# Last attention of a four-head tower: scores as three fp32r passes of split rows, exponents shifted by a constant

## The chip, the cores and the metric

The kernel runs on one core of a Trainium2 chip. The metric is the device time of one execution in microseconds; of the kernel before, three timed executions are known, besides one that the hardware profiler recorded.

## The reference, cut to what matters

An encoder tower (four heads of four layers, each layer a layer norm, an attention and a residual sum) gives `h`, which is normalised; a last attention without weights and a routed expert layer follow. The change touches the line with `_L0_attn_ref`.

```python
def _L0_attn_ref(x):
    raw_weights = jnp.einsum('btk,bsk->bts', x, x)
    weights = jax.nn.softmax(raw_weights, axis=2)
    return jnp.einsum('bts,bsk->btk', weights, x)

h = _L0_tok_ref(...)                       # 16 layers' attentions, then a layer norm
h = h + _L0_attn_ref(_layernorm(h, axis=-1))
h = h + _L0_ffn_ref(_layernorm(h, axis=-1), ...)   # softmax over 16 experts, capacity, expert matmul
```

`x` of the last attention has 4 batches of 512 rows with 128 columns, each row normalised without scale and shift, so that its sum of squares is close to 128. In a softmax any number may be taken off a row's exponents.

## The kernel before, in words

All data stay in the chip's memory. There are `B = 4` batches of `S = 512` rows, cut into `NC = 4` chunks of `P = 128`; the tower is 64 units (layer, head, batch), numbered `u`, and each engine's program is a loop over steps `n` from -4 to 65 in which it works at several units at once: scores of unit `n`, sums of `n - 1`, the output product and the update of the residual of `n - 2` (`update`, L906). Every engine runs its own list in order; semaphores (`wait_ge`, `then_inc`) join them. Nothing else sets the order.

In the tower every product of 128x512 is made of three passes over operands that were split into a high part (a copy rounded to fp32r) and a low part (the difference, in fp32r): L389 to L391 and L401 to L403, and in the expert layer L568 to L570. Where the tower splits the turned rows `z` of a unit, ScalarE writes `zh` (`z_high`) and VectorE `zl` (`z_low`, L896), both from the same bank of PSUM, `XB`.

The last steps, `n = 63` to `65`, hold the last units' sums and updates, and between them on VectorE the work on each batch that ends its tower: `heads_norm(b)` takes the statistics of the sum of the heads, GpSimd turns a variance into a factor (`norm_factors`, L1216; its power is L1222), `encoder_output(b)` normalises (L987), scales (L1010) and shifts (L1011) the rows and takes statistics again, GpSimd makes a second factor, and `attention_rows(b)` writes factor and shift, with which ScalarE makes the rows of the last attention (`normal_rows(b, "y")`, L696).

The last attention of batch `b` then goes like this. TensorE turns the rows into `XB` (`turn_rows`, L438), ScalarE copies them to `zT` (`turned_copy`, L702). For each of four key chunks `kc`, `tail_scores(b, kc)` makes 128 keys by 512 queries in one of two banks: one bf16 pass (L508) that adds minus each query's sum of squares, and an fp32 product of `zT` with itself (L509), which the chip runs as two instructions. The squares come from `attention_square(b)` on VectorE: two small operations and a 128x512 one (L1025). ScalarE takes the exponentials (L724), `tail_values(b, kc)` adds the products with the values (eight instructions for four fp32 matmuls, L497), and VectorE divides and adds the residual in `attended(b)` (L1034 to L1037). `attend(b)` on TensorE weaves these: scores run one chunk ahead of the values, and the first scores of the next batch stand ahead of the last values of this one. `tail_values(b, 0)` waits for the update of the last unit (`b = 0`) or for `attended(b - 1)`.

After `attended(b)` VectorE takes statistics for the expert layer (`attended_norm`), for `b = 0` also ends batch 3's tower (`encoder_output(3)`), writes factors (`experts_input`, `attention_rows(3)`) and splits expert weights (`experts_low`, L970). The routing follows (`logits`, `route`, `choose`, `count_routes`), then ScalarE masks rows by group (`group_rows`, L746), TensorE turns them (`turn_groups`), and 16 rounds of `experts(j)` with `add_experts(j)` and a store end the kernel.

Of the kernel before, what the change touches and what calls it, by code (L numbers as in the profile page):

```python
# [27 lines left out]
F32 = mybir.dt.float32  # L28
F32R = mybir.dt.float32r
BF16 = mybir.dt.bfloat16  # L30
I32 = mybir.dt.int32
U32 = mybir.dt.uint32
ALU = mybir.AluOpType
# [3 lines left out]
P = 128  # L37
B, S = 4, 512
# [48 lines left out]
def tower(nc, ids, times, mask, type_emb, Wq, bq, Wk, bk, Wv, bv, Wo, bo, ln_scale, ln_bias,  # L87
          final_scale, final_bias, switch_w, switch_b, expert_w, expert_b, const, out):
    with ExitStack() as ctx:
        def sb(name, shape, dt=F32):  # L90
            return ctx.enter_context(nc.sbuf_tensor(name, shape, dt))
# [93 lines left out]
        x3_0 = sb("x3_0", [P, NT])  # L185
        factor_of = sb("factor_of", [P, len(NORMS), NC])
        shift_of = sb("shift_of", [P, len(NORMS), NC])
        square = sb("square", [P, B, NC, P], BF16)
        negsq = sb("negsq", [P, NC])
        logit = sb("logit", [P, NT, E])  # L190
        lexp = sb("lexp", [P, NT, E])
        top8 = sb("top8", [P, NT, 8])
# [41 lines left out]

        ew_sub, ew_folded, ew_turned, ew_high, ew_ready = map(sem, "ew_sub ew_folded ew_turned ew_high ew_ready".split())
        shift_ready, rows_normal = sem("shift_ready"), sem("rows_normal")
        summed, square_ready, turned, turned_copied = map(sem, "summed square_ready turned turned_copied".split())
        tail_sc, tail_exp, tail_av, h1_ready, x3_0_ready = map(sem, "tail_sc tail_exp tail_av h1_ready x3_0_ready".split())
        logit_ready, lshift_ready, lexp_ready, routed, cum_ready, group_ready = map(
            sem, "logit_ready lshift_ready lexp_ready routed cum_ready group_ready".split())  # L240
# [31 lines left out]
        def at_least(eng, s, n):  # L272

            if n > 0:
                eng.wait_ge(s, n)
# [49 lines left out]
        def _(pe):  # L325
# [103 lines left out]
            def turn_rows(b, what):  # L429

                i = TURNS.index((b, what))
                if i == 0:
                    pe.wait_ge(ew_ready, 2)
                pe.wait_ge(rows_normal, ROWS.index((b, what)) + 1)
                if i:
                    pe.wait_ge(turned_copied, i)
                for c in range(NC):
                    mm = pe.transpose(XB[:, c * P:(c + 1) * P], val[b][:, c, 0:P] if what == "y" else x3[:, b * NC + c, :], ident)  # L438
                mm.then_inc(turned, 1)
# [61 lines left out]
            def tail_scores(b, kc):  # L501

                if kc == 0:
                    pe.wait_ge(square_ready, b + 1)
                    pe.wait_ge(turned_copied, TURNS.index((b, "y")) + 1)
                if NC * b + kc >= 2:
                    pe.wait_ge(tail_exp, NC * b + kc - 1)
                pe.matmul(SC[kc % 2][:, :], ones[:, :], square[:, b, :, :], start=True, stop=False)  # L508
                pe.matmul(SC[kc % 2][:, :], zT[:, b, kc * P:(kc + 1) * P], zT[:, b, :],  # L509
                          start=False, stop=True).then_inc(tail_sc, 1)  # L510

            def attend(b):
                tail_scores(b, 1)
# [79 lines left out]
        def _(act):  # L593
# [102 lines left out]
                    ins = act.activation(out_, in_, ACT.Identity, scale=factor_of[:, i, c:c + 1], bias=shift_of[:, i, c:c + 1])  # L696
                ins.then_inc(rows_normal, 1)

            def turned_copy(b, i):

                act.wait_ge(turned, i + 1)
                act.copy(zT[:, b, :], XB[:, :]).then_inc(turned_copied, 1)  # L702

            def experts_high(q):
                act.wait_ge(ew_turned, q + 1)
# [8 lines left out]
            for n in STEPS:  # L714
                step(n)
            normal_rows(0, "y")
            turned_copy(0, 0)


            def attention_exps(b):  # L720
                for kc in range(NC):
                    act.wait_ge(tail_sc, NC * b + kc + 1)
                    act.wait_ge(*((tail_av, NC * (b - 1) + kc + 1) if b else (pl_ready, NC * NU)))
                    act.activation(prob[kc][:, :], SC[kc % 2][:, :], ACT.Exp).then_inc(tail_exp, 1)  # L724
                    if b == B - 1 and kc == 1:
                        group_rows(0)
                    if kc == 1 and b < B - 1:
                        normal_rows(b + 1, "y")
                    if kc == 3 and 0 < b < B - 1:
                        normal_rows(b - 1, "x3")  # L730
                    if kc == 2 and b < B - 1:
                        turned_copy(b + 1, TURNS.index((b + 1, "y")))

            def route_exps(b):
                js = slice(b * NC, (b + 1) * NC)
# [18 lines left out]

            attention_exps(0)
            attention_exps(1)
            turned_copy(0, TURNS.index((0, "x3")))
            attention_exps(2)
            route_exps(0)
            turned_copy(1, TURNS.index((1, "x3")))  # L760
            attention_exps(3)
            normal_rows(2, "x3")
            high_rows(0)
            group_rows(1)
            route_exps(1)
            turned_copy(2, TURNS.index((2, "x3")))
            for j in range(NT):
                if j:
                    high_rows(j)
                group_rows(j + 2)  # L770
                if j == 2: normal_rows(3, "x3")
                if j == 3: route_exps(2)
                if j == 4: turned_copy(3, TURNS.index((3, "x3")))
                if j == 7: route_exps(3)

        @block.vector
        def _(dve):
            count = [0]

            def then(ins):  # L780

                count[0] += 1
                ins.then_inc(chain, 1)
                dve.wait_ge(chain, count[0])
# [2 lines left out]
                dve.memset(t[:, :, 0:1], 1.0)  # L787
            dve.memset(half_pi[:, :], float(np.pi / 2))
            dve.memset(half[:, :], -0.5)
            dve.memset(eps_in[:, :], EPS)  # L790
            dve.memset(eps_sum[:, :], H * H * EPS)
            dve.memset(ones[:, :], 1.0)
# [129 lines left out]
            def step(n):  # L922
                nxt, nxt2, nxt3, nxt4, last2 = n + 1, n + 2, n + 3, n + 4, n - 2
                if is_unit(nxt): maxima(nxt, 0)
                if is_unit(nxt): maxima(nxt, 1)
                if pair_of(n, 2) is not None: low_weights(pair_of(n, 2))
                if is_unit(last2): update(last2)
                if n == NU - 1: encoder_output(0)
                if is_unit(nxt): maxima(nxt, 2)
                if is_unit(nxt): maxima(nxt, 3)  # L930
                if has_norm(nxt2): rows_high(nxt2)
                if has_norm(nxt2): z_low(nxt2)
                if n == NU - 2: experts_low(0)
                if n == NU - 1: experts_low(1)
                if is_unit(nxt): t_low(nxt)
                if n < 0: embed(n + B)
                if has_norm(nxt4): z_stats(nxt4)
                if has_norm(nxt2): rows_low(nxt2)
                if has_norm(nxt4): z_moments(nxt4)
                if n == -4:  # L940
                    dve.wait_ge(turns_ready, 1)
                    encode_angles(2)
                    low_weights(0)
                if n == -3:
                    some_keys()
                if n == -2:
                    masks()
                if n == 1:
                    dve.wait_ge(emb_ready, B)
                    dve.memset(x3[:, :, 0:1], 1.0)  # L950
                    for t in val:
                        dve.memset(t[:, :, P:P + 1], 1.0)
                if n == NU - 2:
                    heads_norm(0)
                if n == NU - 1:
                    attention_rows(0)
                    heads_norm(1)
                    attention_square(0)
                    encoder_output(1)
                if n == NU:  # L960
                    attention_rows(1)
                    heads_norm(2)
                    attention_square(1)
                    encoder_output(2)
                if n == NU + 1:
                    heads_norm(3)
# [13 lines left out]
            def factors(b, what):  # L980

                i = NZ + NORMS.index((b, what))
                dve.wait_ge(rstd_ready, i + 1)
                return mv[i % 2][:, :, 0], mv[i % 2][:, :, 1], rstd[i % 2]
# [29 lines left out]
            def attention_rows(b):  # L1014

                mean, _, factor = factors(b, "y")
                shifts(b, "y", mean, factor)

            def attention_square(b):

                _, variance, factor = factors(b, "y")
                then(dve.tensor_tensor(negsq[:, :], variance, factor[:, :], ALU.mult))
                then(dve.scalar_tensor_tensor(out=negsq[:, :], in0=negsq[:, :], scalar=-float(P), in1=factor[:, :],
                                              op0=ALU.mult, op1=ALU.mult))
                dve.tensor_tensor(square[:, b, :, :], ident.unsqueeze(1).to_broadcast([P, NC, P]),  # L1025
                                  negsq[:, :].unsqueeze(2).to_broadcast([P, NC, P]), ALU.mult).then_inc(square_ready, 1)

            for n in STEPS:
                step(n)

            def attended(b):

# [67 lines left out]
            def add_experts(j):  # L1100
# [11 lines left out]
                        then(ins)  # L1112
                ins.then_inc(acc_ready, 1)

            attended(0)
            attention_rows(2)
            attention_square(2)
            attended_norm(0)
            encoder_output(3)
            experts_input(0)  # L1120
            attention_rows(3)
            attention_square(3)
            experts_low(2)
            attended(1)
            attended_norm(1)
            experts_low(3)
            experts_input(1)
            route(0)
            attended(2)
            attended_norm(2)  # L1130
            choose(0)
# [146 lines left out]
```

## Time and profile before

| | us |
|---|---|
| timed executions | 731.78, 732.86, 733.76 (median 732.86) |
| profiled execution, time | 731.37 |
| its span | 729.6 |
| TensorE / VectorE / ScalarE / GpSimd busy | 691.4 / 577.7 / 564.8 / 493.5 |

The span runs from the first to the last recorded instruction; 1.77 us of the profiled execution lie around it. Times in the rows are counted from the start of the span. A matmul's own duration includes the way through the array, which the next matmul overlaps; what a matmul costs in a row of matmuls is the distance from start to start, and that is what the chain of waits shows. TensorE's clock has two levels, 2.4 GHz (granted clock 1.00) and 1.2 GHz (0.50). The last attention takes from about 628 to 671 us of the span, the expert rounds the rest.

### The profile page before, as it was taken

The page shows a single profiled execution, that of the slowest core. Times are in us where ns is not written, and L with a number is a line of the kernel's source. Part 1 is how long each engine was busy: PE and PEld are TensorE (multiplying, and loading weights), DVE is VectorE, ACT ScalarE, POOL GpSimd, SP SyncE. Part 2 cuts the span into 40 slices and gives each one's busy share as a digit, 9 for nine tenths or more (in the row PEclk, how much of TensorE's full clock was granted, in tenths as well). Part 3 has the DMA queues.
Part 4 walks back from the last instruction along what each step waited for, and adds up shares of the span by engine and source line. Part 5 has one row for each costly group of instructions (what it writes and reads, how often), then busy time and mean ns, then how long its engine had stood idle before and what let it go on. Part 6 is the DMA issues. An engine that isn't in the chain of part 4 may idle for free.

```text
span 729.6 us, 12756 instructions
## 1 busy us (share of the span) xinstructions
PE 691.4 (95%) x3703; PEld 560.0 (77%) x3707; DVE 577.7 (79%) x1917; ACT 564.8 (77%) x1107; POOL 493.5 (68%) x643
## 2 busy tenths in 40 slices
PE   3689999999999999999999999999999997699998
PEld 2468888888888888888888888888878785467886
DVE  7875555568888888888888888888888876766896
ACT  2467777689999999999999989899888874357652
POOL 3356776687888888888888887878999977311000
PEclk9999999999999999999999999999999998699999
DMA  6310000000000000000000000000000000000000
GB/s 185 113 59 16 0 16 1 16 1 15 1 16 1 16 1 15 1 15 2 15 1 17 1 15 5 12 8 9 4 12 1 1 1 0 2 0 2 14 23 22
DMA packets 14741, 12.04 MB, mean 17 GB/s; under 512 B 1648, under 2 KB 12464, under 8 KB 14512
## 3 DMA queue, kind: packets, MB, share of 16 engines
q1 hardware_dynamic: 14432, 10.71, 4.8%
q8 instruction: 31, 0.51, 0.3%
q10 hardware_dynamic: 240, 0.52, 0.2%
q14 instruction: 38, 0.31, 0.1%
HBM read 7.02 MB, written 1.05 MB: 11 GB/s over the span
## 4 chain that ended last, share of the span: by engine, by line
PE 80%; POOL 10%; DVE 5%; ACT 2%; issue 2%; DMA 0%; SPq 0%; DVEq 0%; POOLq 0%; ACTq 0%
PE bank L401 7%; PE bank L370 7%; PE bank L391 7%; PE bank L389 7%; PE bank L390 7%; PE bank L403 7%; PE bank L402 7%; PE bank L410 7%; POOL pl L1197 4%; PE bank L350 3%; PE bank L568 2%; PE bank L359 2%; PE bank L569 2%; PE bank L570 2%; PE bank L361 2%
## 5 line engine op out<-in xcount | busy, mean ns | idle before, releaser
L1197 POOL TENSOR_TENSOR pl<-prob,ph 128x512 fp32r<-128x512 f32 x256 | 328.9, 1298 | 64.2 <-ACT ph L658 64.0
L858 DVE CUSTOM_DVE_ANT_0 bank<-bank,key_mask 128x512 f32<-128x512 f32 x256 | 172.3, 714 | 67.4 <-PE bank L370 67.0
L651 ACT ACTIVATE prob<-bank,key_bias 128x512 f32<-128x512 f32 x256 | 175.9, 687 | 63.0 <-PE bank L391 56.5
L658 ACT CAST ph<-prob 128x512 fp32r<-128x512 f32 x256 | 157.2, 615 | 0.0
L401 PE MATMUL bank<-ph,rh 128*128 128x512 f32 x256 | 111.9, 437 | 4.5 <-POOL pl L1197 4.5
L389 PE MATMUL bank<-th,zh 128*128 128x512 f32 x256 | 105.1, 410 | 0.0
L403 PE MATMUL bank<-pl,rh 128*128 128x512 f32 x256 | 101.4, 396 | 0.0
L402 PE MATMUL bank<-ph,rl 128*128 128x512 f32 x256 | 101.0, 394 | 0.0
L391 PE MATMUL bank<-th,zl 128*128 128x512 f32 x256 | 100.9, 394 | 0.0
L390 PE MATMUL bank<-tl,zh 128*128 128x512 f32 x256 | 100.5, 393 | 0.0
L370 PE MATMUL bank<-zh,th 128*128 128x512 f32 x256 | 91.6, 400 | 2.5 <-DVE mcol L858 1.6
L630 ACT ACTIVATE z<-X,shift,rstd 128x127 f32<-128x127 f32 x208 | 85.9, 489 | 7.8 <-POOL shift L1192 7.7
L410 PE MATMUL bank<-wvo,tsum 128*128 128x128 f32 x512 | 68.7, 278 | 4.0 <-DVE h L918 3.3
L410 PEld LDWEIGHTS bank<-wvo,tsum 128*128 128x128 f32 x512 | 65.4, 194 | 8.0 <-issue 4.0
L918 DVE SCALAR_TENSOR_TENSOR X<-bank,rsum,X 128x127 f32<-128x127 f32 x240 | 67.3, 343 | 2.1
L370 PEld LDWEIGHTS bank<-zh,th 128*128 128x128 f32 x256 | 48.7, 191 | 15.7 <-DVE mcol L858 3.4
L893 DVE TENSOR_TENSOR rl<-z,rh 128x512 fp32r<-128x512 f32 x52 | 59.8, 1151 | 0.0
L401 PEld LDWEIGHTS bank<-ph,rh 128*128 128x128 f32 x256 | 48.8, 190 | 11.6 <-POOL pl L1197 6.4
L898 DVE TENSOR_TENSOR zl<-bank,zh 128x512 fp32r<-128x512 f32 x52 | 36.0, 692 | 26.7 <-ACT zh L636 26.7
L403 PEld LDWEIGHTS bank<-pl,rh 128*128 128x128 f32 x256 | 48.5, 189 | 10.6
L391 PEld LDWEIGHTS bank<-th,zl 128*128 128x128 f32 x256 | 48.2, 188 | 10.6
L390 PEld LDWEIGHTS bank<-tl,zh 128*128 128x128 f32 x256 | 48.6, 190 | 8.6
(173 smaller groups left out, 1290.9 us busy)
## 6 DMA issues: line engine op xcount, KB each, us to landing
X<-X SPq DMA_DIRECT2D x4, 768.0 KB, 3.8
zT<-in_mask_BS_i SPq DMA_DIRECT2D x1, 1024.0 KB, 5.0
w_raw<-in_L_tok_Wq SPq DMA_DIRECT2D x16, 64.0 KB
w_raw<-in_L_tok_Wk SPq DMA_DIRECT2D x16, 64.0 KB
w_raw<-in_L_tok_Wv SPq DMA_DIRECT2D x16, 64.0 KB
w_raw<-in_L_tok_Wo SPq DMA_DIRECT2D x16, 64.0 KB
out_h<-acc_out SPq DMA_DIRECT2D x16, 64.0 KB, 1.5
x<-in_x ACTq DMA_DIRECT2D x1, 256.0 KB, 3.5
```

What stands on the lines that cost most here:

```text
L370: pe.matmul(SA[c % 2][:, :], th[u % 2][:, c * P:(c + 1) * P], zh[b][:, :], start=True, stop=True).then_inc(sa_ready, 1)
L389: pe.matmul(o, zh[b][:, ks], th[u % 2][:, :], start=True, stop=False)
L390: pe.matmul(o, zh[b][:, ks], tl[u % 2][:, :], start=False, stop=False)
L391: pe.matmul(o, zl[b][:, ks], th[u % 2][:, :], start=False, stop=True).then_inc(sc_ready, 1)
L401: pe.matmul(TT[:, :], rh[b][:, kc, :], ph[kc][:, :], start=(kc == 0), stop=False)
L402: pe.matmul(TT[:, :], rl[b][:, kc, :], ph[kc][:, :], start=False, stop=False)
L403: pe.matmul(TT[:, :], rh[b][:, kc, :], pl[kc][:, :], start=False, stop=(kc == NC - 1)).then_inc(av_done, 1)
L410: mm = pe.matmul(OT[:, c, :], tsum[:, c * P:(c + 1) * P], wvo[u // B % 2][:, :], start=True, stop=True)
L651: act.activation(prob[kc][:, :], SC[kc % 2][:, :], ACT.Exp, bias=key_bias[:, u % B * NC + kc:u % B * NC + kc + 1]).then_inc(exp_done, 1)
L658: act.copy(ph[kc][:, :], prob[kc][:, :]).then_inc(ph_ready, 1)
L858: dve.tensor_tensor_reduce(out=sa, in0=sa, in1=key_mask[:, u % B, :], scale=1.0, scalar=-3e38, op0=ALU.add, op1=ALU.max, accum_out=mcol[:, ...
L1197: pool.tensor_tensor(pl[kc][:, :], prob[kc][:, :], ph[kc][:, :].bitcast(F32), ALU.subtract).then_inc(pl_ready, 1)
```

## The change

`attention_square`, its tiles and its semaphore go, and with them the bf16 pass. The turned rows of the last attention are split like the tower's: `turned_copy(b, "y")` on ScalarE now writes `zh[b]`, and a new function on VectorE, `turned_low(b)`, writes `zl[b]` from `XB` and adds to a new semaphore `turned_split`. A score is three fp32r passes, high by high, high by low and low by high. The exponent's shift is the constant -64 for every row, given to the exponential as a column of bias (`away`). `tail_scores(b, 0)` waits for `turned_split` instead of for the squares and the copy; `turn_rows` waits for the splits that have to be read from `XB` before it is written again. On VectorE, `turned_low(0)` and `turned_low(1)` stand behind the loop of steps, `attention_rows(2)` moves ahead of `attended(0)`, `turned_low(2)` stands ahead of `attended(1)` and `turned_low(3)` ahead of `attended(2)`.

```diff
@@ turn_rows, TensorE
+                at_least(pe, turned_split, sum(w == "y" for _, w in TURNS[:i]))
@@ tail_scores, TensorE
                 if kc == 0:
-                    pe.wait_ge(square_ready, b + 1)
-                    pe.wait_ge(turned_copied, TURNS.index((b, "y")) + 1)
+                    pe.wait_ge(turned_split, b + 1)
                 if NC * b + kc >= 2:
                     pe.wait_ge(tail_exp, NC * b + kc - 1)
-                pe.matmul(SC[kc % 2][:, :], ones[:, :], square[:, b, :, :], start=True, stop=False)
-                pe.matmul(SC[kc % 2][:, :], zT[:, b, kc * P:(kc + 1) * P], zT[:, b, :],
-                          start=False, stop=True).then_inc(tail_sc, 1)
+                ks = slice(kc * P, (kc + 1) * P)
+                o = SC[kc % 2][:, :]
+                pe.matmul(o, zh[b][:, ks], zh[b][:, :], start=True, stop=False)
+                pe.matmul(o, zh[b][:, ks], zl[b][:, :], start=False, stop=False)
+                pe.matmul(o, zl[b][:, ks], zh[b][:, :], start=False, stop=True).then_inc(tail_sc, 1)
@@ turned_copy, ScalarE
-            def turned_copy(b, i):
-                act.wait_ge(turned, i + 1)
-                act.copy(zT[:, b, :], XB[:, :]).then_inc(turned_copied, 1)
+            def turned_copy(b, what):
+                act.wait_ge(turned, TURNS.index((b, what)) + 1)
+                act.copy(zh[b][:, :] if what == "y" else zT[:, b, :], XB[:, :]).then_inc(turned_copied, 1)
@@ attention_exps, ScalarE
-                    act.activation(prob[kc][:, :], SC[kc % 2][:, :], ACT.Exp).then_inc(tail_exp, 1)
+                    act.activation(prob[kc][:, :], SC[kc % 2][:, :], ACT.Exp, bias=away[:, 0:1]).then_inc(tail_exp, 1)
@@ VectorE, start
+            dve.memset(away[:, :], -P / 2)
@@ VectorE, steps 63 and 64
                     heads_norm(1)
-                    attention_square(0)
                     encoder_output(1)
...
                     heads_norm(2)
-                    attention_square(1)
                     encoder_output(2)
@@ VectorE, functions
-            def attention_square(b):
-                _, variance, factor = factors(b, "y")
-                then(dve.tensor_tensor(negsq[:, :], variance, factor[:, :], ALU.mult))
-                then(dve.scalar_tensor_tensor(out=negsq[:, :], in0=negsq[:, :], scalar=-float(P), in1=factor[:, :],
-                                              op0=ALU.mult, op1=ALU.mult))
-                dve.tensor_tensor(square[:, b, :, :], ident.unsqueeze(1).to_broadcast([P, NC, P]),
-                                  negsq[:, :].unsqueeze(2).to_broadcast([P, NC, P]), ALU.mult).then_inc(square_ready, 1)
+            def turned_low(b):
+                dve.wait_ge(turned_copied, TURNS.index((b, "y")) + 1)
+                dve.tensor_tensor(zl[b][:, :], XB[:, :], zh[b][:, :].bitcast(F32), ALU.subtract).then_inc(turned_split, 1)
@@ VectorE, behind the loop of steps
+            turned_low(0)
+            turned_low(1)
+            attention_rows(2)
             attended(0)
-            attention_rows(2)
-            attention_square(2)
             attended_norm(0)
             encoder_output(3)
             experts_input(0)
             attention_rows(3)
-            attention_square(3)
             experts_low(2)
+            turned_low(2)
             attended(1)
             attended_norm(1)
             experts_low(3)
             experts_input(1)
             route(0)
+            turned_low(3)
             attended(2)
```

## Rows read from the trace of the kernel before

**Rows 1.** The page, chain that ended last: share of the span by engine.
```profile
PE 80%; POOL 10%; DVE 5%; ACT 2%; issue 2%; DMA 0%; SPq 0%; DVEq 0%; POOLq 0%; ACTq 0%
```
**Rows 2.** The chain, 596 to 645 us: start, us, engine, tile, line.
```profile
627.76 1.46 POOL rstd L1222
...
633.30 1.13 DVE h L918 x4
...
634.57 1.13 PE bank L497 x8
635.70 0.22 PE bank L508
635.91 0.86 PE bank L509 x2
...
637.21 0.89 PE bank L497 x8
```
**Rows 3.** TensorE in short stretches: length, busy (count), granted clock, DMA share, GB/s.
```profile
615.85:615.95 0.10, 0.10 (x1) 0.97 0.00 0
...
633.00:633.10 0.10, 0.10 (x2) 0.94 0.00 0
...
728.50:728.75 0.25, 0.00 (x0) 0.67 0.64 183
```
**Rows 4.** TensorE in order of time: start, us, line, operation [idle before, releaser].
```profile
613.00 0.40 PE L403 MATMUL bank<-pl,rh 128*128 128x512 f32 x1
615.65 0.57 PE L401 MATMUL bank<-ph,rh 128*128 128x512 f32 x1 [2.26 <-POOL pl L1197]
...
621.56 0.63 PE L402 MATMUL bank<-ph,rl 128*128 128x512 f32 x1
621.99 0.63 PE L403 MATMUL bank<-pl,rh 128*128 128x512 f32 x1
...
629.96 1.92 PE L509 MATMUL bank<-zT 128*128 128x512 f32 x2 [1.14 <-ACT zT L702]
...
725.54 0.40 PE L570 MATMUL bank<-eh,tl 128*128 128x512 f32 x1
```
**Rows 5.** VectorE in order of time.
```profile
627.65 0.69 DVE L1025 TENSOR_TENSOR square<-K,negsq 128x512 bf16<-128x512 f32 x1
...
634.46 0.87 DVE L863 BATCH_NORM_STATS2 stats<-h 128x6 f32<-128x128 f32 x4
635.36 0.38 DVE L871 BATCH_NORM_AGGREGATE mv<-stats 128x2 f32<-128x6 f32 x4
642.07 0.17 DVE L1034 RECIPROCAL rsum<-bank 128x2 f32<-128x2 f32 x1 [6.33 <-PE bank L497]
...
650.97 0.17 DVE L992 COPY factor_of<-rstd 128x4 f32<-128x4 f32 x1 [1.01 <-POOL rstd L1222]
...
652.12 0.68 DVE L970 TENSOR_TENSOR el<-bank,eh 128x512 fp32r<-128x512 f32 x1
...
652.98 1.12 DVE L1037 SCALAR_TENSOR_TENSOR h<-bank,rsum,h 128x128 f32<-128x128 f32 x4
```
**Rows 6.** GpSimd's power, all twelve: count, shortest/median/longest ns, first and last start.
```profile
L1222 POOL TENSOR_TENSOR rstd<-veps,half x12: 1006/1007/1450, 607.1 to 674.1; 128x4 f32<-128x4 f32 x12
```
**Rows 7.** Three lines' instructions, columns as in rows 6.
```profile
L898 DVE TENSOR_TENSOR zl<-bank,zh x52: 690/692/693, 27.3 to 591.7; 128x512 fp32r<-128x512 f32 x52
...
L651 ACT ACTIVATE prob<-bank,key_bias x256: 663/689/698, 41.7 to 609.3; 128x512 f32<-128x512 f32 x128
...
L724 ACT ACTIVATE prob<-bank x16: 573/597/603, 631.9 to 667.6; 128x512 f32<-128x512 f32 x16
```
**Rows 8.** The chain, 640 to 730 us: one pass of the expert products.
```profile
672.26 0.23 PE bank L568
```
**Rows 9.** ScalarE in order of time.
```profile
634.10 1.64 ACT L696 ACTIVATE val<-h,shift_of,factor_of 128x128 f32<-128x128 f32 x4
...
670.27 1.28 ACT L746 ACTIVATE xg<-x,group 128x128 f32<-128x128 f32 x4
```

More of the change, by code:

```diff
@@ L187, in tower @@
         shift_of = sb("shift_of", [P, len(NORMS), NC])
-        square = sb("square", [P, B, NC, P], BF16)
-        negsq = sb("negsq", [P, NC])
+        away = sb("away", [P, 1])
         logit = sb("logit", [P, NT, E])
@@ L236, in tower @@
         shift_ready, rows_normal = sem("shift_ready"), sem("rows_normal")
-        summed, square_ready, turned, turned_copied = map(sem, "summed square_ready turned turned_copied".split())
+        summed, turned, turned_copied, turned_split = map(sem, "summed turned turned_copied turned_split".split())
         tail_sc, tail_exp, tail_av, h1_ready, x3_0_ready = map(sem, "tail_sc tail_exp tail_av h1_ready x3_0_ready".split())
@@ L716, in _ @@
             normal_rows(0, "y")
-            turned_copy(0, 0)
+            turned_copy(0, "y")
             def attention_exps(b):
@@ L731, in attention_exps @@
                     if kc == 2 and b < B - 1:
-                        turned_copy(b + 1, TURNS.index((b + 1, "y")))
+                        turned_copy(b + 1, "y")
             def route_exps(b):
@@ L756, in _ @@
             attention_exps(1)
-            turned_copy(0, TURNS.index((0, "x3")))
+            turned_copy(0, "x3")
             attention_exps(2)
             route_exps(0)
-            turned_copy(1, TURNS.index((1, "x3")))
+            turned_copy(1, "x3")
             attention_exps(3)
@@ L765, in _ @@
             route_exps(1)
-            turned_copy(2, TURNS.index((2, "x3")))
+            turned_copy(2, "x3")
             for j in range(NT):
@@ L772, in _ @@
                 if j == 3: route_exps(2)
-                if j == 4: turned_copy(3, TURNS.index((3, "x3")))
+                if j == 4: turned_copy(3, "x3")
                 if j == 7: route_exps(3)
```

## The prediction

> **What bounds the kernel now.** I read the page's chain first: TensorE carries 80% of it and GpSimd 10% [rows 1]. The change lies wholly behind the tower, so that share says little; what counts is the chain in that stretch. There the end is not TensorE's work. From 607 to 634 us the chain runs through GpSimd's powers and VectorE's row work, and its last piece is the update of the last unit, 633.30 to 634.43, which releases the first values' products on TensorE at 634.57 [rows 2]. By then TensorE has already made the scores of chunks 0 and 1 (from 629.96 on [rows 4]): they cost nothing, being hidden behind VectorE. From 634.57 to 642 TensorE is the chain. VectorE waits 6.33 us there and starts `attended(0)` at 642.07 [rows 5]. Then VectorE leads again until `attended(1)`, whose products start at 652.98 [rows 5]; TensorE leads after that, and from 672 on the expert rounds run at 0.23 us a pass [rows 8], untouched by the change.
>
> The second thing to see is the clock. It fell to 1.2 GHz at 615.94, after TensorE had stood idle for 2.26 us, rose again at 633.01, and fell once more at 728.58, after the last matmul [rows 3, 4]. Both falls came about 2.6 us after the last matmul ahead of the gap had ended (613.00 + 0.40 to 615.94; 725.54 + 0.40 to 728.58), although in the first case work had just come back. The rise came 3.05 us after TensorE returned to unbroken work at 629.96.
>
> **The score itself.** Before: 0.22 (squares) + 0.86 (fp32) = 1.08 us at the full clock [rows 2]. After: three passes of 0.23 [rows 8] = 0.69, so 0.39 less. At the low clock a pass is 0.43 (621.99 less 621.56 [rows 4]), a score 1.28. Sixteen scores would give 6.2 us if all lay on the path.
>
> **The squares.** Squares 0 and 1 run while VectorE waits for GpSimd's power anyway, so their time on VectorE is covered. But the two powers beside them are long: 1.46 us beside the square at 627.65 (the other of the two took 1.40), against 1.007 for the median of twelve [rows 2, 5, 6]. Both lie on the chain. I take them to fall to 1.01: 0.39 + 0.45, about -0.8 at the update of the last unit, which then ends near 633.6. Bounds: nothing, and -0.8. The Trainium skill's GPSIMD Engine Reference, Specifications, says the same of the cause: GpSimd shares its memory interfaces with VectorE and contends with VectorE instructions of two SBUF inputs, as the square is. By it `turned_low`, with one input in PSUM, would slow no power.
>
> **The split for batch 0: where I see the loss.** `turned_low(0)` stands behind the whole loop of steps. Its rows are turned and copied by 629, but on VectorE it is queued behind the update of the last unit and `heads_norm(3)`, 0.87 + 0.38 [rows 5]. It starts near 634.85 (633.6 plus 1.25) and takes 0.69 like L898 [rows 7], so the first scores start near 635.6 instead of 629.96. What was hidden is now exposed: two scores, then the values. TensorE's clock is low (it has been since 616, and TensorE is idle from 628 to 635.6). If it rises some 3 to 5 us after 635.6, both scores run low: 1.28 + 0.2 for the first one's way through the array + 1.28, to 638.4. ScalarE's exponential of chunk 1 takes 0.69 and not 0.60, as L651 with its bias column against L724 [rows 7], to 639.1; behind it stands `normal_rows(1, "y")`, 1.64 [rows 9], to 640.65; the turn of batch 1 waits for that. Beside it TensorE does values 0 and scores 2 until 640.2 to 640.9. Then 0.44 (the turn, 636.77 to 637.21 [rows 2]), 0.89 (values [rows 2]), 0.69, 0.89, 0.69 and 0.91 bring `attended(0)` to 645.4, against 642.07: **+3.4**. Bounds: with the full clock from 635.6 on the same list gives 644.2 (+2.1); with a rise as late as 642, 646.4 (+4.3). `turned_low(1)` stands directly behind, with 2.5 us of TensorE work to hide its copy and split (0.6 + 0.7): nothing.
>
> **From `attended(0)` to `attended(1)`.** On before's clock (3.4 to be added): VectorE loses `attention_rows(2)` (0.15, now ahead, in its idle time) and squares 2 and 3. A square with its two small operations and their waits is 1.0 (650.97 to 652.12, less 0.15 for the rows [rows 5]). The split of expert weights at 652.12 comes near 650.1, `turned_low(2)` ends near 651.4. But now `tail_scores(2, 0)` waits for that, and `attended(1)` needs the values 3 of batch 1 behind it: 0.69 + 0.17 + 0.91, so 653.25 against 652.72 before (its products less 0.26 [rows 5]): **+0.5**. TensorE's own list in that time (1.13 + 0.69 + 0.44 + 0.89 + 0.69 + 0.89 from 643.62, which is 642.07 + 0.26 + 1.12 and the way of the semaphore) ends at 648.35, and it stands idle for **3.1 us**. In before these scores were made early and no such gap existed. Behind it come turn, scores (2, 1), the copy and `logits(0)`, in series.
>
> **The clock in that gap.** Both falls in the trace came 2.6 us after a matmul's end [rows 3, 4]; 3.1 us is longer. If the clock falls here too, scores (2, 0) (1.45), values 3 (1.8), the turn and scores (2, 1) run at half speed (1.8 is twice the 0.89 of rows 2), 1.6 us later at `attended(1)` and some 2.2 by the values of batch 2, since the rise takes 3 us or more of work. I take the fall as likelier. The Trainium skill (TensorE: Matmul & The Clock Gate, Part 1: The HAM clock gate) states that the low clock is the default and only activity releases it, and that the moment differs from run to run; that speaks against a change that trades scores for idle time, and the two falls agree with it. By it the gap alone would decide nothing for certain, which leaves both cases below open.
>
> **From there on.** The eight scores of batches 2 and 3 are 0.39 shorter, but batch 2's wait for `normal_rows(3, "y")`, which sits behind the later exponentials, and `turned_low(3)` behind `route(0)` leave `attended(2)` at +0.3. Exponentials at +0.09 and `attended(2)` put the values of batch 3 at +0.4. Only scores (3, 2) and (3, 3) then pay in full (-0.8), which lets `group_rows(1)` (670.27 [rows 9]) start 0.4 earlier. Sum of this part and the one before it, without a fall: **-0.4**. The expert rounds follow with the same length.
>
> **The sum**, on the profiled execution's 731.37 (span 729.6 and 1.77 around it): +3.4 - 0.4 = +3.0 without a second fall, +3.0 + 2.2 = +5.2 with it. The timed median lies 1.49 above the profiled time, and that one below all three. I add half, 0.75: part of the distance may be a later rise of the clock in before, which the 3.4 already holds for after.
>
> **The cases.**
> - *Two slow stretches* (forecast): 731.37 + 5.2 + 0.75 = 737.3. Chance 0.50. For it: the gap of 3.1 against falls after 2.6.
> - *No second fall*: 735.1. Chance 0.27. For it: only two falls are seen, and the one at 615.94 came when the gap was already over. It stands at the edge of what a measurement of this kernel can tell from no change, 0.3% (2.2 us, so 735.06).
> - *Not slower*: the clock is up when the first scores start, or at once after. Place: 635.6 us. The first part costs 2.1 and not 3.4, the sum is +1.7, 733.8. It decides if the granted clock reads 1.00 before 636 and no second fall comes. Against it: 7.6 us of idle ahead, at a clock already low. Chance 0.12.
> - *The scores pay*: all 0.39 x 16 = 6.2 off, 726.6. That needs `turned_low(0)` to run by 630, and VectorE's list puts it behind the update that ends at 633.6. Chance 0.04.
> - *The clock stays low longer* in both stretches, past the turns: another +2 to +3, 740. [...] Chance 0.07.
>
> **How the numbers follow.** Forecast 737.3. The range 733.6 to 739.8 leaves out the two outer cases and some of the middle ones' edges. Slower by over 0.3%: 0.50, the late clock's 0.07, half of the second case, 0.70 in all. Within 0.3%: the other half and the third, 0.25. Faster: 0.05.
>
> **What would show it.** The first three-pass score starts near 635.6, behind `turned_low(0)`; the two powers at 1.01; `attended(0)` near 645.4; TensorE idle for about 3 us ahead of `tail_scores(2, 0)`, with `turned_low(2)` as its releaser; the granted clock 0.50 in a second stretch near 655 us. A first score before 632, or a pass over 0.3 us at the full clock, would make me wrong in kind; a clock that stays up in the second gap, in size.

## The result and the profile after

The changed kernel takes 736.73 us (median of 6, 735.84 to 738.34) against 732.97 us (731.78 to 733.76): ratio 1.0056, 95% interval 1.0042 to 1.0070. It is slower by 3.8 us; 737.3 was forecast.

The profiled execution took 738.34 us with a span of 736.6. Its span is 7.0 us longer than that of before, but not all of this belongs to the change. The output of unit 62 on TensorE, which lies before anything that the change touches, starts at 613.11 against 611.54: 1.57 us were lost in the tower. I call this the tower's shift and take it off when I set a time of a kernel beside one of before ("on before's clock"); each profile has its own. Of the 7.0 us, 5.43 arise behind that output, in the changed stretch. The lines of before that the differences below are taken from are these (the output of unit 62, the start of `attended(1)`, the second `turn_groups`):

```profile
611.54 1.16 PE L410 MATMUL bank<-wvo,tsum 128*128 128x128 f32 x8 [0.68 <-ACT tsum L663]
...
652.72 0.16 DVE L1034 RECIPROCAL rsum<-bank 128x2 f32<-128x2 f32 x1
...
671.60 0.66 PE L555 MATMUL bank<-K,xg 128*128 128x128 f32 x4 [0.32 <-ACT xg L746]
```

The shift itself is mostly a low stretch of the clock at 48 us. It shows in the granted clock of TensorE in short windows (start:end, length, busy (count), granted clock, DMA share, GB/s):

```profile
47.50:48.00 0.50, 0.50 (x3) 1.00 0.00 0
48.00:48.50 0.50, 0.50 (x3) 0.56 0.00 0
...
51.00:51.50 0.50, 0.50 (x5) 0.53 0.00 0
...
618.00:618.50 0.50, 0.19 (x1) 0.59 0.00 0
...
641.50:642.00 0.50, 0.50 (x4) 0.52 0.00 0
...
655.50:656.00 0.50, 0.00 (x0) 0.63 0.00 0
...
662.00:662.50 0.50, 0.50 (x6) 0.54 0.00 0
```

Read the fourth number: the clock is at its low level from about 48.1 to 51.5 us (nothing of the change is near), from 618.1 to 642.0, and again from 655.6 to 662.5. Before had one low stretch ahead of the end, 616 to 633 [rows 3].

The instructions at the turning points, in order of time (start, us, engine, line, operation, [idle before, releaser]; lines are those of the changed file):

```profile
613.11 1.16 PE L409 MATMUL bank<-wvo,tsum 128*128 128x128 f32 x8 [0.68 <-ACT tsum L664]
...
619.86 1.02 POOL L1221 TENSOR_TENSOR rstd<-veps,half 128x4 f32<-128x4 f32 x1
...
628.92 1.01 POOL L1221 TENSOR_TENSOR rstd<-veps,half 128x4 f32<-128x4 f32 x1
...
634.02 1.12 DVE L922 SCALAR_TENSOR_TENSOR h<-bank,rsum,h 128x127 f32<-128x127 f32 x4
635.17 0.87 DVE L867 BATCH_NORM_STATS2 stats<-h 128x6 f32<-128x128 f32 x4
636.08 0.38 DVE L875 BATCH_NORM_AGGREGATE mv<-stats 128x2 f32<-128x6 f32 x4
636.37 0.66 DVE L1026 TENSOR_TENSOR zl<-bank,zh 128x512 fp32r<-128x512 f32 x1
...
637.09 0.79 PE L509 MATMUL bank<-zh 128*128 128x512 f32 x1 [7.09 <-DVE zl L1026]
...
647.15 0.17 DVE L1031 RECIPROCAL rsum<-bank 128x2 f32<-128x2 f32 x1 [2.48 <-PE bank L497]
...
655.19 0.68 DVE L972 TENSOR_TENSOR el<-bank,eh 128x512 fp32r<-128x512 f32 x1
655.79 0.68 DVE L1026 TENSOR_TENSOR zl<-bank,zh 128x512 fp32r<-128x512 f32 x1
...
656.52 0.80 PE L509 MATMUL bank<-zh 128*128 128x512 f32 x1 [3.09 <-DVE zl L1026]
...
659.93 0.17 DVE L1031 RECIPROCAL rsum<-bank 128x2 f32<-128x2 f32 x1 [3.46 <-PE bank L497]
...
678.57 0.66 PE L556 MATMUL bank<-K,xg 128*128 128x128 f32 x4 [0.31 <-ACT xg L749]
```

Two waits on `zl L1026` are new, 7.09 and 3.09 us long. TensorE's longest wait in the last attention of before is the 1.14 us ahead of its first scores [rows 4]. In front of the first stand the last unit's update (L922) and `heads_norm(3)` (L867, L875) on VectorE; in front of the second the split of expert weights (L972). `attended(0)` starts at 647.15, or 645.58 on before's clock, against 642.07 [rows 5].

### The profile page after: what moved, and what is told of

Same layout as the page of the kernel before. It is cut to its first block, busy times and chain, and to the rows that moved or that the text cites. A ratio compares the mean times of both kernels' runs of the same rounds, so it can differ in the third digit from the quotient of the medians.

```text
span 736.6 us, 12752 instructions
## 1 busy us (share of the span) xinstructions
PE 690.2 (94%) x3707; PEld 564.7 (77%) x3707; DVE 575.2 (78%) x1910; ACT 566.3 (77%) x1107; POOL 492.5 (67%) x643
## 4 chain that ended last, share of the span: by engine, by line
PE 80%; POOL 9%; DVE 5%; ACT 3%; issue 2%; DMA 0%; SPq 0%; DVEq 0%; POOLq 0%; ACTq 0%
PE bank L400 7%; PE bank L369 7%; PE bank L390 7%; PE bank L388 7%; PE bank L389 7%; PE bank L402 7%; PE bank L401 7%; PE bank L409 7%; POOL pl L1196 4%; PE bank L349 3%; PE bank L569 2%; PE bank L358 2%; PE bank L570 2%; PE bank L571 2%; PE bank L360 2%
## 5 line engine op out<-in xcount | busy, mean ns | idle before, releaser
L922 DVE SCALAR_TENSOR_TENSOR X<-bank,rsum,X 128x127 f32<-128x127 f32 x240 | 67.3, 343 | 2.1
```

## The experiments

My theory after this: the loss is made by the places of `turned_low(0)` and `turned_low(2)` in VectorE's list, and enlarged by the low clock; the rest of the change gains. Rivals: the three passes or the bias column are slow themselves; the waits are harmless because VectorE leads anyway; the waits cost, but the clock doesn't. A table of all runs first; times are on before's clock, so the tower's shift is taken off. "End of list" is the start of the second `turn_groups`, from where the expert rounds run alike in all of them.

| kernel | `attended(0)` | `attended(1)` | end of list | median us | ratio to before (95%) |
|---|---|---|---|---|---|
| before | 642.07 | 652.72 | 671.60 | 732.97 | |
| changed | 645.58 | 658.36 | 677.00 | 736.73 | 1.0056 (1.0042 to 1.0070) |
| e8, changed again | 645.97 | 658.60 | 676.64 | 735.90 | 1.0044 (1.0030 to 1.0057) |
| e1, split 0 early | 642.66 | 655.45 | 673.49 | 732.88 | 1.0000 (0.9988 to 1.0013) |
| e2, split 2 early | 645.53 | 654.77 | 673.95 | 733.83 | 1.0016 (1.0007 to 1.0024) |
| e3, both early | 640.71 | 649.96 | 668.01 | 728.94 | 0.9956 (0.9941 to 0.9971) |
| e7, no squares | 642.81 | 651.47 | 669.79 | 728.56 | 0.9944 (0.9929 to 0.9959) |
| e4, busy gap 2 | 645.53 | 656.80 | 674.84 | 735.01 | 1.0036 (1.0023 to 1.0049) |
| e5, busy gap 1 | 645.53 | 657.50 | 675.84 | 735.96 | 1.0050 (1.0036 to 1.0064) |
| e9, the same, paced | 644.32 | 656.96 | 674.99 | 735.68 | 1.0043 (1.0028 to 1.0057) |
| e6, two squares back | 646.40 | 657.66 | 675.71 | 737.01 | 1.0060 (1.0045 to 1.0074) |
| e10, both early and busy | 640.72 | 649.96 | 667.99 | 728.86 | 0.9952 (0.9938 to 0.9966) |

### e1: the first split earlier in VectorE's list

```diff
@@ encoder_output(b), VectorE
                 then(ins)
+                if b == 2: turned_low(0)
                 then(dve.tensor_tensor(h3, h3, fin_s...
@@ behind the loop of steps
-            turned_low(0)
             turned_low(1)
```

> The changed kernel with turned_low(0) moved ahead: it runs inside encoder_output(2), behind the normalisation, and no longer behind the last unit's update and heads_norm(3). Theory (the place of the split in VectorE's list costs the first stretch): the first scores start near 632 of the span instead of 635.5 (both on the clock of before, the tower's start taken off), the update of the last unit ends 0.66 us later, the values of batch 0 follow it at once; attended(0) 3.4 to 4.9 us earlier, the whole kernel about 4 us faster than the changed one, ratio to before 1.000 (0.998 to 1.002). Rival (the passes or the bias column themselves are slow): the time stays, ratio 1.0056.

The kernel is as fast as before (1.0000). Its timeline:

```profile
630.00 0.69 DVE L1006 TENSOR_TENSOR zl<-bank,zh 128x512 fp32r<-128x512 f32 x1
...
630.74 0.80 PE L509 MATMUL bank<-zh 128*128 128x512 f32 x1 [1.93 <-DVE zl L1006]
...
634.70 2.06 PE L497 MATMUL bank<-val,prob 128*128 128x129 f32 x8 [1.03 <-DVE h L922]
...
643.01 0.17 DVE L1033 RECIPROCAL rsum<-bank 128x2 f32<-128x2 f32 x1 [2.63 <-PE bank L497]
```

With a tower's shift of 0.35, the first score starts at 630.39, the values wait for the update again (`h L922`) as in before, and `attended(0)` comes at 642.66, 3.3 us earlier than in e8. The passes and the bias column are the same, so they were not what cost 3.5 us. The 3.4 to 4.9 us that were expected there were not quite reached: the clock stayed low until 638.4 (on before's clock), and the first values take 2.06 us and not 1.13 [rows 2]. What that costs can be read off e3, whose lists are the same up to `attended(0)`: there the clock rose at 633.4, and `attended(0)` came 1.95 us earlier. The second wait is untouched (3.09 us), and the clock fell in it, at 652.4 of the span.

### e2: the third split earlier

```diff
@@ encoder_output(b), VectorE
                 then(dve.tensor_tensor(h3, h3, fin_b...
+                if b == 3: turned_low(2)
                 stats_of(b, "y", h0[:, b, :])
@@ behind the loop of steps
-            turned_low(2)
             attended(1)
```

> The changed kernel with turned_low(2) moved ahead: it runs inside encoder_output(3), behind the two scalings, and no longer behind attention_rows(3) and experts_low(2). Theory: TensorE's idle stretch of 3.1 us ahead of tail_scores(2, 0) shrinks below 1, the clock doesn't fall a second time, attended(1) comes 3.5 us earlier, the kernel 3.5 to 4.2 us faster than the changed one, ratio to before 1.000 to 1.001. Rival (the chain through VectorE sets attended(1) anyway and the gap is harmless): under 1 us, ratio 1.004 or more.

From `attended(0)` to `attended(1)` it takes 9.24 us instead of 12.63 in e8: 3.4 less, as expected. Some 2.0 of that is the place (against 11.27 in e4, where the clock stays up), the rest the clock. But the whole comes only 2.1 us below the repeated changed kernel and 2.9 below the first medians, less than expected, and one expectation is wrong: the clock did fall, later and without a long wait.

```profile
654.65 0.66 PE L438 MATMUL bank<-K,x 128*128 128x128 f32 x4 [1.07 <-ACT x L697]
...
655.99 1.06 PE L532 MATMUL bank<-cols,zT 128*128 128x16 f32 x8
656.90 1.95 PE L497 MATMUL bank<-val,prob 128*128 128x129 f32 x8
```

and in the windows:

```profile
657.00:657.25 0.25, 0.25 (x3) 0.57 0.00 0
```

Ahead of the fall lie 1.07 us of idle time, a turn, one score, and the short products of `logits` (16 columns). `tail_values` (L497) then takes 1.95 us; at the same place in e3, at the full clock, it takes 1.14.

### e3: both

The two edits above together.

> Both splits moved ahead. Theory: the two gains add, 7 to 8 us faster than the changed kernel, ratio to before 0.994 to 0.996, and the granted clock rises before 640 and stays at 1.00 until the end. Rival (one stretch's gain is eaten by the next wait): ratio 0.999 to 1.001.

The median is 728.94 us, 3.9 us below that of before's runs beside it (732.88); the ratio, 0.9956 (0.9941 to 0.9971), stands for 3.2 us, 2.1 to 4.3. Against the changed kernel it is 7 to 8 us. The two gains more than add: below e8, e1 gained 3.0, e2 2.1 and e3 7.0. In e3's profile the clock also rose 5 us sooner than in e1 and did not fall as it did in e2.

```profile
630.27 0.79 PE L509 MATMUL bank<-zh 128*128 128x512 f32 x1 [1.93 <-DVE zl L1006]
...
634.23 1.13 PE L497 MATMUL bank<-val,prob 128*128 128x129 f32 x8 [1.03 <-DVE h L922]
...
649.55 0.66 PE L438 MATMUL bank<-K,x 128*128 128x128 f32 x4 [1.06 <-ACT x L697]
...
649.86 0.16 DVE L1034 RECIPROCAL rsum<-bank 128x2 f32<-128x2 f32 x1
```

No wait on a split is longer than 1.93 us. The clock rose at 633.3 and stayed up; the same short list around `logits` that ended in a fall in e2 didn't here.

### e7: the squares away, the scores as they were

The kernel before with half of the change: no squares, constant shift, one fp32 product of the turned copy, no split.

```diff
-                pe.matmul(SC[kc % 2][:, :], ones[:, :], square[:, b, :, :], start=True, stop=False)
                 pe.matmul(SC[kc % 2][:, :], zT[:, b, kc * P:(kc + 1) * P], zT[:, b, :],
-                          start=False, stop=True).then_inc(tail_sc, 1)
+                          start=True, stop=True).then_inc(tail_sc, 1)
...
-                    ... ACT.Exp).then_inc(tail_exp, 1)
+                    ... ACT.Exp, bias=away[:, 0:1]).then_inc(tail_exp, 1)
...
-                    attention_square(0)
```

> The kernel before with half of the change: the squares and their pass go and the exponent's shift is the constant, but the scores stay one fp32 product of the turned copy, without any split. Theory (the loss lies in the split's place, the rest of the change gains): both powers at 1.01, values of batch 0 0.8 us earlier, attended(0) 1.4 earlier, attended(1) some 2 earlier, the kernel 2 to 3.5 us faster than before, ratio 0.995 to 0.997. Rival (the squares are hidden everywhere and their removal is worth nothing): ratio 0.999 to 1.001.

The median is 728.56 us, ratio 0.9944: 4.3 us faster than before, somewhat more than expected. So the squares are not hidden. Against e3, which has the three passes on top and ran on the same chip, no difference can be told (728.94 and 728.56, with intervals that overlap): taking the squares and their pass away is as large a gain as the best whole.

```profile
634.35 2.06 PE L496 MATMUL bank<-val,prob 128*128 128x129 f32 x8 [0.83 <-ACT prob L721]
...
643.40 0.17 DVE L1021 RECIPROCAL rsum<-bank 128x2 f32<-128x2 f32 x1 [7.88 <-PE bank L496]
```

The profile shows less than the median. With a tower's shift of 0.59, the two powers take 1.02 and 1.01 and the values of batch 0 start 0.8 us earlier, as expected. But the clock rises only at 638.3 (before: 633.0), the first values take 2.06 us, and `attended(0)` comes 0.7 us later than in before, not 1.4 earlier. At the end of the list 1.8 us are gained. A score as one fp32 product costs 0.86 us and as three passes 0.69 [rows 2, 8], but the three passes bring four operations on VectorE and a wait with them.

### e4: TensorE busy in the second wait

```diff
                 if kc == 0:
+                    if b == 2:
+                        for _ in range(12):
+                            pe.matmul(TB[:, :], zh[1][:, 0:P], zh[1][:, :], start=True, stop=True)
                     pe.wait_ge(turned_split, b + 1)
```

> The changed kernel with 12 more fp32r matmuls (128x512, into a bank that nothing reads then) on TensorE just ahead of the wait for the split of batch 2; the result is untouched. Nothing of the queues changes, only TensorE is busy in the idle stretch of 3.1 us. Theory (the clock falls in that stretch and makes the work behind it slow): the granted clock stays 1.00, attended(1) comes 1.6 us earlier, the kernel 1.6 to 2.4 us faster than the changed one, ratio to before 1.002 to 1.0035. Rival (the wait alone costs): ratio 1.0056.

```profile
651.99 2.98 PE L506 MATMUL bank<-zh 128*128 128x512 f32 x12
655.31 0.50 PE L512 MATMUL bank<-zh 128*128 128x512 f32 x1 [0.34 <-DVE zl L1029]
```

The score behind the wait starts at the full clock (0.50, not 0.80), no second fall follows, and `attended(0)` to `attended(1)` takes 11.27 us, against 12.78 in the changed kernel's profile and 12.63 in e8: 1.4 to 1.5 us for the clock alone, close to the 1.6 expected. e6, which has no added work and in whose profile the clock happens to stay up here, has 11.26, so it is the clock and not something else that the added matmuls do. At the end of the list it is 1.4 us against e8 and 2.1 against the first profile (29.31 from `attended(0)` on, in e6 as well, against 30.67 and 31.42). The medians show 0.9 us below e8 and 1.7 below the first, and the intervals overlap; in time alone the rival isn't ruled out. One reason is seen in e6: the fall doesn't come in every execution.

### e5 and e9: TensorE busy in the first wait

e5 puts 16 of the same matmuls ahead of the wait for batch 0.

```diff
+                    if b == 0:
+                        for _ in range(16):
+                            pe.matmul(TB[:, :], zh[1][:, 0:P], zh[1][:, :], start=True, stop=True)
                     pe.wait_ge(turned_split, b + 1)
```

> The changed kernel with 16 more such matmuls just ahead of the wait for the split of batch 0, in the idle stretch of 7 us. Theory: the clock is up when the first scores start, they take 0.69 instead of 1.28, ScalarE's rows of batch 1 are ready earlier, attended(0) comes 1.2 to 1.4 us earlier; the second stretch stays slow; ratio to before 1.0035 to 1.0045. Rival (the low clock of the first stretch is hidden behind ScalarE or VectorE): ratio 1.0056.

This one failed as a test. In its windows (tower's shift 0.32):

```profile
628.75:629.00 0.25, 0.25 (x3) 0.72 0.00 0
...
635.50:635.75 0.25, 0.00 (x0) 0.93 0.00 0
635.75:636.00 0.25, 0.14 (x1) 0.50 0.00 0
```

The clock rose during the added work, the rest of it ran at twice the speed, TensorE then stood idle for 3.31 us, and the clock fell at 635.8, just before the first score started. `attended(0)` is where it was, and the ratio, 1.0050, is above the 1.0035 to 1.0045 expected. e9 spreads 21 matmuls by two more waits:

```diff
+                    if b == 0:
+                        for i in range(21):
+                            if i == 10:
+                                pe.wait_ge(stats_ready, norm_of(NU) + NORMS.index((2, "y")) + 1)
+                            if i == 16:
+                                pe.wait_ge(x_updated, NU)
+                            pe.matmul(TB[:, :], zh[1][:, 0:P], zh[1][:, :], start=True, stop=True)
```

> e5_busy_gap1 done again, because there the clock rose after a few of the 16 matmuls, they ended 3.3 us before the first scores, and the clock fell again just as the scores began. Here 21 such matmuls are spread over the stretch: 10 at once, 6 behind the statistics of batch 2's rows, 5 behind the update of the last unit. Theory: the granted clock reads 1.00 when the first scores start at 635.5, attended(0) comes at 644.2 to 644.6 instead of 645.5 (clock of before), the kernel 1 to 1.3 us faster than the changed one, ratio to before 1.0025 to 1.004. Rival (ScalarE's rows of batch 1 or VectorE hide the low clock there): attended(0) at 645.5, ratio as the changed kernel's, 1.0044 to 1.0056.

```profile
635.97 0.50 PE L516 MATMUL bank<-zh 128*128 128x512 f32 x1 [0.47 <-DVE zl L1033]
...
638.26 1.64 ACT L704 ACTIVATE val<-h,shift_of,factor_of 128x128 f32<-128x128 f32 x4
...
639.95 0.65 PE L438 MATMUL bank<-K,val 128*128 128x128 f32 x4 [0.38 <-ACT val L704]
...
644.72 0.17 DVE L1038 RECIPROCAL rsum<-bank 128x2 f32<-128x2 f32 x1 [2.62 <-PE bank L497]
```

Now the first score starts at the full clock, and `attended(0)` comes at 644.32 on before's clock, 1.2 us earlier than in the changed kernel, as expected. ScalarE's rows of batch 1 end it (0.38 us of wait on `val L704`). The time doesn't show it: the ratio, 1.0043, is that of e8 (1.0044) and lies above the 1.0025 to 1.004 that were expected. In the trace the low clock costs 1.2 us; in time it stays unresolved.

### e6: two squares back

`attention_square(0)` and `(1)` again at their old places in VectorE's list of the changed kernel; nobody waits for them.

```diff
                     heads_norm(1)
+                    attention_square(0)
                     encoder_output(1)
...
                     heads_norm(2)
+                    attention_square(1)
                     encoder_output(2)
```

> The changed kernel with squares 0 and 1 computed again on VectorE at their old places, with nobody waiting for them. Theory (VectorE's operation on two SBUF inputs holds up GpSimd's power): the two powers take 1.40 and 1.45 instead of 1.02 and 1.01, the update of the last unit ends 0.8 us later, the kernel about 0.8 us slower than the changed one, ratio to before 1.0065. Rival (the powers were long for another reason): powers at 1.01, ratio 1.0056.

```profile
619.77 0.69 DVE L1031 TENSOR_TENSOR square<-K,negsq 128x512 bf16<-128x512 f32 x1
619.95 1.39 POOL L1234 TENSOR_TENSOR rstd<-veps,half 128x4 f32<-128x4 f32 x1
...
629.30 0.69 DVE L1031 TENSOR_TENSOR square<-K,negsq 128x512 bf16<-128x512 f32 x1
629.41 1.45 POOL L1234 TENSOR_TENSOR rstd<-veps,half 128x4 f32<-128x4 f32 x1
...
657.40 0.50 PE L511 MATMUL bank<-zh 128*128 128x512 f32 x1 [3.08 <-DVE zl L1039]
```

The powers are long again, as long as they were in before, whose chain has

```profile
618.30 1.40 POOL rstd L1222
```

and the 1.46 of rows 2, and each begins within the square beside it. `attended(0)` comes at 646.40, 0.8 us later than in the changed kernel, as expected. The median rises from 735.90 (e8) to 737.01, and the interval (1.0045 to 1.0074) overlaps that of e8; the trace is the proof here, not the time. By chance this profile shows something else: the wait for the split of batch 2 lasts 3.08 us as in the others, and the clock does not fall in it (the score behind it takes 0.50 us, not 0.80).

### e8: the changed kernel again

> The changed kernel unaltered, on the chip and beside the runs of before that the three experiments of this call have, for their differences; its profile is a second one. Expected: ratio to before 1.0042 to 1.007; TensorE idle for 3.1 us ahead of the scores of batch 2 again; if the low stretch of the clock early in the tower (about 48 to 51 us) of the first profile has nothing to do with the change, it may be missing here.

Ratio 1.0044. The low stretch at 48 us is missing (granted clock 1.00 throughout 47 to 52 us), and the tower's shift is -0.20 instead of 1.57: so that part of the first profile's 7.0 us was not the change. Of the twelve profiles, only e6's has the low stretch too, with a shift of 1.63; the shifts of the others lie between -0.20 and 0.59. The waits are 7.09 and 3.08 us; the clock fell at 654.6 of the span and rose at 658.0.

### e10: both early and TensorE kept busy

e3 with 12 added matmuls in idle time: 6 ahead of the last unit's output, 4 ahead of the first scores, 2 ahead of the first values.

```diff
@@ output(u)
+                if u == NU - 1:
+                    for _ in range(6):
+                        pe.matmul(TB[:, :], zh[1][:, 0:P], zh[1][:, :], start=True, stop=True)
```

> e3_both_early with 12 more fp32r matmuls in idle time of TensorE in the first stretch: 6 ahead of the last unit's output, 4 ahead of the first scores, 2 ahead of the first values. Theory (what is left of the low clock there costs up to a microsecond, and more in some executions than in others): the clock rises by 633, median 0.5 to 1 us below e3_both_early, ratio to before 0.994 to 0.995, with less spread. Rival (the low clock is hidden behind VectorE there): ratio 0.9956.

The clock rises at 629.4 instead of 633.4 (both on before's clock), and nothing follows: `attended(0)` at 640.72 against 640.71 in e3, median 728.86 against 728.94. In e3's profile the scores made at the low clock are ready before the update of the last unit anyway. The spread is about the same (728.02 to 730.29 against 727.68 to 730.65), so the rival holds, and what spreads these runs over 2 to 3 us stays open.

## Why the prediction was right, point by point

- **The powers** (-0.8, taken as sure): 1.02 and 1.01 instead of 1.40 and 1.46. The update ends at 635.14, which is 633.57 on before's clock; 633.6 was forecast. e6 shows the cause. That GpSimd contends with VectorE instructions of two SBUF inputs, as the Trainium skill has it (GPSIMD Engine Reference, Specifications), agrees with 1.39 and 1.45 us beside a square and 1.01 without.
- **The first scores**: forecast 635.6, seen 635.52. The idle time ahead of them, put at 7.6 us, is 7.09. The price of the list behind them, +3.4, was +3.5 in the profile and +3.5 to +3.9 in the three others with the same list up to there (e2, e4, e8). e1 shows that it is the place in VectorE's list, e9 that 1.2 of it is the clock (the bounds' difference, 3.4 less 2.1, was 1.3).
- **The second wait**: forecast 3.1 us, seen 3.09. Without a fall `attended(0)` to `attended(1)` takes 11.27 (e4) against 10.65 in before, +0.6 for a forecast of +0.5.
- **The second fall**: it came in the profile, 2.2 us after the last matmul ahead of the wait had ended, and cost 1.5 us at `attended(1)` (forecast 1.6) and 2.1 at the end of the list (forecast 2.2). In the other profiles with the fall it cost less, 1.0 to 1.5 at the end of the list (e1, e5, e8, e9, against the 29.31 of e4). The ground for it, "3.1 is longer" than the 2.6 us of the two falls in before, did not hold as a measure: behind the idle stretch of 2.3 us at the end of the tower the clock fell in all twelve profiles, 2.3 to 4.9 us after the last matmul ahead of it, while e6 passes the wait of 3.08 without a fall and e2 has one behind 1.07. The case *No second fall* was not wrong but a share of the executions: of six profiles with that wait (changed, e1, e5, e6, e8, e9) five show the fall and one doesn't. The Trainium skill's remark that the moment differs from run to run (TensorE: Matmul & The Clock Gate, Part 1) is made of the clock's rise, and the rises agree with it in kind: 3.1 us behind the first score in e3, 8.0 in e1, with the same lists.
- **The rest** (-0.4): without a fall, from `attended(0)` to the end of the list, 29.31 in e4 and e6 against 29.53 in before: -0.2. The sign is right, the size half.
- **The sum**: +5.2 was forecast for the profile, +5.43 seen. In the medians it is 3.8. The distance between profile and median is the part that I had sized by halving an offset: before's profile (731.37) lies below all six of its timed runs (731.78 to 733.76), and the changed kernel's own (738.34) is the slowest of its six. The sum of rows therefore overstated what the medians show by 1.4 us, while its base, the profile, lay 1.6 below before's median; with the 0.75 that I added, the forecast came out 0.6 too high. That two errors of about a microsecond and a half cancelled so far is in part luck, for the half was a guess. What makes before's typical execution slower than its profile wasn't tried: there is one profile of it. A later rise of the clock, which the prediction named, is a candidate. e7, which has before's order, rises at 638.3 and not at 633.0, and between e1 and e3 such a difference is worth 1.95 us. Of the 23 runs of before beside these three, the eleven with a mean granted clock of 0.985 or 0.986 all took over 732.7 us, and the eight below 732 had 0.988 to 0.990. It isn't the whole, for four runs above 733 had 0.988 to 0.991.
- **Scores that pay in full** (the 0.39 each): 0.22 of the 0.39 is the squares' pass, the other 0.17 the three passes. e7 has only the first part and is as fast as e3, which has both, so the three passes with their splits bring nothing that can be measured. I had counted both as one term. The case *The scores pay* (726.6) takes the 6.2 off the timed median; from the base of the other cases, 731.37 + 0.75, it would be 725.9.

## What to carry to other kernels

An operation that is added to an engine's list costs its place there, not its duration: 0.66 us on VectorE cost 3.5 us because 5 us of other work stood ahead of it (it starts at 634.80 on before's clock, in e1 at 629.65), and moving two lines up turned a loss of 3.8 us into a gain of 3 to 4. When a change has two halves, a kernel with one half alone (here e7) shows which of them earns; here the simpler one was as good as the best whole. In this kernel a wait that left TensorE idle had to be priced with the clock behind it, as a chance and not as a certainty, and a profile's difference is set against medians only after the stretches that the change can't reach have been taken off.

## What the runs showed of the hardware that was not expected

- The clock can fall without a long wait. In e2 it fell at 657.0 after 1.07 us of idle time, a turn, one score and products of 16 columns; the same list in e3 and e10 passed without a fall. In the changed kernel's first profile it fell at 48.1, and in e6's at 48.0, behind an idle time of 1.50 us; five other profiles (e1, e5, e7, e9, e10) have the same 1.50 us at that place and no fall.
- The moment of the rise differs between executions of the same instructions. e1 and e3 have the same lists up to `attended(0)`; the clock rose 8.0 us after the start of the first score in e1 and 3.1 us in e3, and `attended(0)` came 1.95 us apart.
- Work added to keep the clock up can end too early because it succeeds: in e5 the rise halved the time of the added matmuls, and the clock fell again 3.2 us after the last of them had ended.
